# The inverse deviation of a layer norm spread by two fp32r products, and the router's bias added on VectorE

### What does this kernel compute?

```python
# x: 64 clips x 375 frames x 128; 46 patches of 16 frames, stride 8; all float32
h = tokens(x)                                        # einsum of patches with W, plus b
h = h + attention(layernorm(h)) @ w_out + b_out      # 8 heads of 16, over the 46 tokens of a clip
n = layernorm(h)                                     # (x - mean) / sqrt(var + 1e-5)
logits = n @ router_w + router_b                     # 64 experts
top_w, top_idx = top_k(softmax(logits), 42)
comb = scatter(softmax(top_w), top_idx)
h = h + sum over e of comb[:, e] * (gelu(n @ w1[e] + b1[e]) @ w2[e] + b2[e])
```

### Which lines change?

In the mixed turns the spread becomes two fp32r products that add up in PSUM. GpSimd splits the inverse deviation into a high part (rounded to fp32r) and a low part (the rest) and builds a diagonal of each, in buffers that both norms share. The spreads behind the mixed turns stay as they were. The router's bias is loaded onto all partitions and added by VectorE to the logits as it reads them from PSUM; the product of a row of ones with the bias goes. A copy of the ones in fp32r is made by GpSimd at the start, and TensorE waits for it.

```diff
-                     (rb_sb[:, :], router_b.rearrange("(a e) -> a e", a=1)),
+                     (rb_sb[:, :], router_b.rearrange("(a e) -> a e", a=1).to_broadcast([P, E])),
...
+            def invert_halves(n, a, l, other, m):
+
+                pool.wait_ge(l["ve"], n + 1)
+                pool.tensor_tensor(inv[0:PN, a + 1, :], inv[0:PN, a, :], minus_half[0:PN, :], ALU.pow).then_inc(l["inv"], 1)
+                pool.wait_ge(l["inv"], 3 * n + 1)
+                pool.tensor_copy(inv_hi[0:PN, :], inv[0:PN, a + 1, :]).then_inc(l["inv"], 1)
+                pool.wait_ge(l["inv"], 3 * n + 2)
+                pool.tensor_tensor(inv_lo[0:PN, :], inv[0:PN, a + 1, :], inv_hi[0:PN, :].bitcast(F32), ALU.subtract).then_inc(l["inv"], 1)
+                pool.wait_ge(l["inv"], 3 * n + 3)
+                if n:
+                    pool.wait_ge(l["wide"], n)
+                if m:
+                    pool.wait_ge(other["wide"], m)
+                for half, part in ((diag_hi, inv_hi), (diag_lo, inv_lo)):
+                    pool.tensor_tensor(half[0:PN, :].rearrange("p (a n) -> p a n", a=GP),
+                                       ident[0:PN, 0:PN].rearrange("p (a n) -> p a n", a=1).to_broadcast([PN, GP, PN]),
+                                       part[0:PN, :].bitcast(F32).rearrange("p (a n) -> p a n", n=1).to_broadcast([PN, GP, PN]),
+                                       ALU.mult).then_inc(l["diag"], 1)
+
             pool.memset(q_st[:, :, :, :], 0.0).then_inc(at_s["zero"], 1)
+            pool.tensor_copy(ones_r[:, :], ones_sq[:, :]).then_inc(s_centring, 1)
...
                     for g in due(t, pos, "invert"):
-                        invert(g, 2, l2, norm_buffers(g)[1])
+                        invert_halves(g, 2, l2, ln, min(g + 3, GROUPS - 1))
                     if pos == 1 and first_norm(t) is not None:
-                        invert(first_norm(t), 0, ln, diag)
+                        invert_halves(first_norm(t), 0, ln, l2, max(first_norm(t) - 2, 0))
...
+            def spread_halves(n, l, bank):
+
+                pe.wait_ge(l["diag"], 2 * n + 2)
+                pe.matmul(ps[:, bank, 0:GN], ones_r[0:PN, :], diag_lo[0:PN, :], start=True, stop=False)
+                pe.matmul(ps[:, bank, 0:GN], ones_r[0:PN, :], diag_hi[0:PN, :], start=False, stop=True).then_inc(l["wide"], 1)
...
-                pe.matmul(out, ones_row[:, :], rb_sb[:, :].rearrange("p (a e) -> p a e", a=1)
-                          .to_broadcast([1, RT, E]), start=True, stop=False, skip_group_check=True)
                 for k, at_col in enumerate(rt_cols):
                     mm = pe.matmul(out[:, k * E:(k + 1) * E], norm_buffers(g)[2][:, at_col:at_col + P], rw_sb[:, :],
-                                   start=False, stop=(k == RT - 1), skip_group_check=True)
+                                   start=True, stop=True)
...
                     for g in due(t, pos, "spread"):
-                        second_spread(g)
+                        spread_halves(g, l2, LN_BANK)
...
                     if pos == 3 and first_norm(t) is not None:
-                        spread(first_norm(t), ln, LN_BANK, diag)
+                        spread_halves(first_norm(t), ln, LN_BANK)
...
                     dve.wait_ge(r_s["lg"], g + 1)
-                    chain(g, 1, dve.reduce_max(rmax, scores, AX_X))
-                    dve.tensor_tensor(rp, scores, wide(rmax), ALU.subtract).then_inc(r_s["sub"], 1)
+                    chain(g, 1, dve.tensor_tensor(rp, scores, rb_sb[:, :].rearrange("p (t e) -> p t e", t=1)
+                                                  .to_broadcast([P, RT, E]), ALU.add))
+                    chain(g, 2, dve.reduce_max(rmax, rp, AX_X))
+                    dve.tensor_tensor(rp, rp, wide(rmax), ALU.subtract).then_inc(r_s["sub"], 1)
```

More of the change, by code:

```diff
@@ L48, in audio_tower @@
     LASTDROP = DROP - 8 * (ROUNDS - 1)
-    ROUTE_STEPS = 2 * ROUNDS + 7
+    ROUTE_STEPS = 2 * ROUNDS + 8
     comb_dram = nc.dram_tensor("comb_scratch", (E, TOK), F32).ap()
@@ L64, in audio_tower @@
         ones_mean = sb("ones_mean", [P, P])
-        ones_row = sb("ones_row", [1, P])
         centring = sb("centring", [P, P])
@@ L74, in audio_tower @@
         rw_sb = sb("rw_sb", [P, E])
-        rb_sb = sb("rb_sb", [1, E])
+        rb_sb = sb("rb_sb", [P, E])
         b1_raw = sb("b1_raw", [P, P])
@@ L88, in audio_tower @@
         inv = sb("inv", [P, 4, GP])
+        inv_hi = sb("inv_hi", [P, GP], F32R)
+        inv_lo = sb("inv_lo", [P, GP], F32R)
+        diag_hi = sb("diag_hi", [P, GN], F32R)
+        diag_lo = sb("diag_lo", [P, GN], F32R)
+        ones_r = sb("ones_r", [P, P], F32R)
         minus_half = sb("minus_half", [P, GP])
@@ L251, in due, with halved @@
             return [g] if (t - at) % 2 == 0 and pos == where and 0 <= g < GROUPS else []
+        def halved(n, l):
+            return min(n, GROUPS - 1 if l is ln else LAST_MIXED + 1)
         block = ctx.enter_context(nc.Block())
@@ L334, in _ @@
             pool.memset(ones_mean[:, :], 1.0 / D).then_inc(s_const, 1)
-            pool.memset(ones_row[:, :], 1.0).then_inc(s_const, 1)
             pool.memset(eps_cols[:, :], EPS).then_inc(s_const, 1)
@@ L340, in _ @@
             pool.memset(zeros2[:, :], 0.0).then_inc(s_const, 1)
-            pool.wait_ge(s_const, 7)
+            pool.wait_ge(s_const, 6)
             pool.affine_select(out=head_mask[:, :], in_=head_mask[:, :], compare_op=ALU.is_ge, fill=0.0, base=0,
                                pattern=[[-HD, HEADS]], channel_multiplier=1).then_inc(s_const, 1)
-            pool.wait_ge(s_const, 8)
+            pool.wait_ge(s_const, 7)
             pool.affine_select(out=head_mask[:, :], in_=head_mask[:, :], compare_op=ALU.is_ge, fill=0.0, base=HD - 1,
                                pattern=[[HD, HEADS]], channel_multiplier=-1).then_inc(s_const, 1)
-            pool.wait_ge(s_const, 9)
+            pool.wait_ge(s_const, 8)
             def invert(n, a, l, diag):
@@ L353, in invert @@
                 pool.tensor_tensor(inv[0:PN, a + 1, :], inv[0:PN, a, :], minus_half[0:PN, :], ALU.pow).then_inc(l["inv"], 1)
-                pool.wait_ge(l["inv"], n + 1)
+                pool.wait_ge(l["inv"], n + 1 + 2 * halved(n, l))
                 pool.tensor_tensor(diag[0:PN, :].rearrange("p (a n) -> p a n", a=GP),
@@ L385, in mask @@
                 if i == 0:
-                    pool.wait_ge(s_const, 10)
+                    pool.wait_ge(s_const, 9)
                 pool.wait_ge(at_s["k"], i + 1)
@@ L517, in variance @@
                 mm.then_inc(l["var"], 1)
+            def spread_halves(n, l, bank):
+                pe.wait_ge(l["diag"], 2 * n + 2)
+                pe.matmul(ps[:, bank, 0:GN], ones_r[0:PN, :], diag_lo[0:PN, :], start=True, stop=False)
+                pe.matmul(ps[:, bank, 0:GN], ones_r[0:PN, :], diag_hi[0:PN, :], start=False, stop=True).then_inc(l["wide"], 1)
             def spread(n, l, bank, diag):
-                pe.wait_ge(l["diag"], n + 1)
+                pe.wait_ge(l["diag"], n + 1 + halved(n, l))
                 pe.matmul(ps[:, bank, 0:GN], ones_sq[0:PN, :], diag[0:PN, :], start=True, stop=True).then_inc(l["wide"], 1)
@@ L526, in _ @@
             pe.wait_ge(s_wt_lo, 4)
-            pe.wait_ge(s_centring, 1)
+            pe.wait_ge(s_centring, 2)
             def unit(t, k):
@@ L1065, in _ @@
             dve.wait_ge(s_ident, 2)
-            dve.wait_ge(s_const, 9)
+            dve.wait_ge(s_const, 8)
             dve.tensor_tensor(centring[:, :], ident[:, :], ones_mean[:, :], ALU.subtract).then_inc(s_centring, 1)
@@ L1127, in route @@
                     dve.wait_ge(r_s["lg"], g + 1)
-                    chain(g, 1, dve.reduce_max(rmax, scores, AX_X))
-                    dve.tensor_tensor(rp, scores, wide(rmax), ALU.subtract).then_inc(r_s["sub"], 1)
+                    chain(g, 1, dve.tensor_tensor(rp, scores, rb_sb[:, :].rearrange("p (t e) -> p t e", t=1)
+                                                  .to_broadcast([P, RT, E]), ALU.add))
+                    chain(g, 2, dve.reduce_max(rmax, rp, AX_X))
+                    dve.tensor_tensor(rp, rp, wide(rmax), ALU.subtract).then_inc(r_s["sub"], 1)
                 if q == 1:
                     dve.wait_ge(r_s["act"], g + 1)
-                    chain(g, 2, dve.reduce_sum(rsum, rp, AX_X))
-                    chain(g, 3, dve.reciprocal(rinv, rsum))
+                    chain(g, 3, dve.reduce_sum(rsum, rp, AX_X))
+                    chain(g, 4, dve.reciprocal(rinv, rsum))
                     dve.wait_ge(r_s["neg"], g + 1)
                     dve.tensor_scalar(rneg, rinv, -1.0, None, ALU.mult).then_inc(r_s["inv"], 1)
-                    search(g, 0, 4)
+                    search(g, 0, 5)
                 if q == 2:
-                    search(g, 1, 6)
+                    search(g, 1, 7)
                 if q == 3:
-                    search(g, 2, 8)
+                    search(g, 2, 9)
                     dve.wait_ge(r_s["ex"], g + 1)
```

(6 more changed lines are left out.)

### What did one profiled run look like?

How to read it: one execution, slowest core, us unless ns; L and a number is a source line. 1 busy time by engine, 2 the same in 40 slices (tenths; PEclk the granted TensorE clock), 3 DMA queues, 4 the chain that set the end, 5 groups by cost and what they waited for, 6 DMA issues and landing times.

```text
span 1300.6 us, 21744 instructions
## 1 busy us (share of the span) xinstructions
PE 1258.7 (97%) x6828; PEld 1042.2 (80%) x6828; DVE 1105.6 (85%) x1350; ACT 955.5 (73%) x1453; POOL 329.2 (25%) x290
## 2 busy tenths in 40 slices
PE   6999996699999999999999999999999999999998
PEld 6888884468888888888888888888888888888886
DVE  3457775479999999999999999999999999999997
ACT  3456654368887888878888778888788887888876
POOL 2334443212222222222222222222222222222220
PEclk8999997599999999999999999999999999999999
DMA  8322100233333323333333333333333333333321
GB/s 192 83 72 61 37 2 1 81 99 110 109 109 109 109 109 109 109 109 112 111 112 116 111 115 113 118 114 113 112 111 109 109 109 109 109 109 109 109 101 47
DMA packets 44850, 129.69 MB, mean 100 GB/s; under 512 B 4818, under 2 KB 32786, under 8 KB 36754
## 3 DMA queue, kind: packets, MB, share of 16 engines
q1 hardware_dynamic: 44566, 128.49, 30.0%
q10 hardware_dynamic: 252, 0.77, 0.3%
HBM read 126.98 MB, written 2.26 MB: 99 GB/s over the span
## 4 chain that ended last, share of the span: by engine, by line
PE 92%; DVE 3%; DMA 1%; POOL 1%; issue 1%; ACT 1%; SPq 0%; DVEq 0%; ACTq 0%; POOLq 0%
PE ps L756 14%; PE ps L746 13%; PE ps L747 13%; PE ps L745 13%; PE ps L758 13%; PE ps L757 13%; PE ps L484 2%; PE ps L500 2%; PE ps L501 1%; PE ps L502 1%; PE ps L585 1%; PE ps L522 1%; PE ps L573 1%; PE ps L508 1%; PE ps L515 1%
## 5 line engine op out<-in xcount | busy, mean ns | idle before, releaser
L988 ACT ACTIVATE gbuf<-ps,b_col 128x512 f32<-128x512 f32 (+1 forms) x768 | 512.3, 667 | 200.3 <-PE ps L747 200.0
L1229 DVE TENSOR_TENSOR gbuf<-gbuf,cbuf 128x1024 f32<-128x1024 f32 (+1 forms) x384 | 512.2, 1334 | 70.9 <-ACT gbuf L988 59.0
L1236 DVE TENSOR_TENSOR parts_lo<-gbuf,parts_hi 128x1024 fp32r<-128x1024 f32 (+1 forms) x384 | 475.2, 1238 | 6.1 <-ACT parts_hi L997 6.1
L997 ACT ACTIVATE parts_hi<-gbuf 128x1024 fp32r<-128x1024 f32 (+1 forms) x384 | 390.0, 1016 | 5.6 <-DVE gbuf L1229 5.6
L756 PE MATMUL ps<-parts_lo,w_hi 128*128 128x512 f32 (+1 forms) x768 | 300.2, 391 | 1.4 <-DVE parts_lo L1236 1.2
L745 PE MATMUL ps<-x_lo,w_hi 128*128 128x512 f32 (+1 forms) x768 | 293.9, 383 | 3.6 <-ACT gbuf L988 3.5
L746 PE MATMUL ps<-x_hi,w_lo 128*128 128x512 f32 (+1 forms) x768 | 295.4, 385 | 0.0
L747 PE MATMUL ps<-x_hi,w_hi 128*128 128x512 f32 (+1 forms) x768 | 294.7, 384 | 0.0
L758 PE MATMUL ps<-parts_hi,w_hi 128*128 128x512 f32 (+1 forms) x768 | 293.6, 382 | 0.0
L757 PE MATMUL ps<-parts_hi,w_lo 128*128 128x512 f32 (+1 forms) x768 | 292.8, 381 | 0.0
L373 POOL TENSOR_TENSOR pool_tick<-eps_cols 128x1 f32<-128x1 f32 x62 | 12.1, 195 | 766.4 <-PE ps L758 766.4
(11 more groups left out here) (131 smaller groups left out, 854.1 us busy)
## 6 DMA issues: line engine op xcount, KB each, us to landing
cbuf<-comb_scratch SPq DMA_DIRECT2D x62, 1472.0 KB, 6.4
w_raw<-in_L_ffn_w SPq DMA_DIRECT2D x128, 128.0 KB, 5.9
gbuf<-in_x SPq DMA_DIRECT2D x30, 256.0 KB
gbuf<-in_x SPq DMA_DIRECT2D x30, 112.0 KB
cbuf<-comb_scratch SPq DMA_DIRECT2D x4, 512.0 KB, 4.9
out_y<-cbuf SPq DMA_DIRECT2D x5, 256.0 KB, 2.8
W_raw<-in_L_tok_W SPq DMA_DIRECT2D x1, 1024.0 KB, 6.0
cbuf<-comb_scratch SPq DMA_DIRECT2D x2, 448.0 KB, 4.3
```

Source lines behind the costliest of these rows:

```text
L988: act.activation(gbuf[:, gs, s:s + m], ps[:, 6 + t % 2, 0:m], ACT.Gelu, bias=b1_col[:, b, :]).then_inc(gelu_done, 1)
L997: act.activation(g_hi[:, gs, s:s + n], gbuf[:, gs, s:s + n], ACT.Copy).then_inc(hi_done, 1)
L1229: dve.tensor_tensor(gbuf[:, gs, s:s + n], gbuf[:, gs, s:s + n], cbuf[:, cs, s:s + n], ALU.mult).then_inc(mul_done, 1)
L1236: dve.tensor_tensor(g_lo[:, gs, s:s + n], gbuf[:, gs, s:s + n], g_hi[:, gs, s:s + n].bitcast(F32), ALU.subtract).then_inc(lo_done, 1)
```

### How long did it take before?

| | |
|---|---|
| median of three runs | 1301.58 us |
| the profiled execution's own time | 1302.34 us |
| its span in the profile | 1300.6 us |
| TensorE busy | 1258.7 us, 97% |
| VectorE busy | 1105.6 us, 85% |
| ScalarE busy | 955.5 us, 73% |
| GpSimd busy | 329.2 us, 25% |
| chain that ended last, TensorE's share | 92% |
| mean granted TensorE clock | 0.979 |

### Faster or slower?

The kernel needs nearly the same time, 0.22% more.

The changed kernel takes 1305.03 us (median of 13 runs, 1304.21 to 1306.08), against 1302.01 us (13 runs, 1299.30 to 1304.19) for the kernel before: a ratio of 1.0022, 95% interval 1.0014 to 1.0030, about 3 us slower (1.8 to 3.9). The profiled execution itself took 1304.40 us, with a span of 1302.3 us.

The account below looks back on a forecast made before the run. TensorE was taken to bound the kernel in the mixed turns. Savings of 3.2 us (spreads) and 2.5 us (bias), together 5.7, stood against about 8 us lost waiting for GpSimd: some 2 us slower, 1303.4 us, within 1299.5 to 1307.0.

Parts of the forecast that it names:

- TensorE sets the end in the mixed turns: In the mixed turns the chain of waits runs almost wholly through TensorE's matmuls; what stretches or shortens its stream moves the end.
- The wait ahead of the second norm's spread: GpSimd's added 1.3 to 1.6 us against 0.13 us slack makes TensorE wait, five times: about 8 us lost.
- the way to the other side: GpSimd's short operations and mask come early enough to hide half of the wait; savings stand, at 1299.5 us.
- Saving of the spreads: On TensorE, fp32r pairs at 0.35 us replace fp32 spreads at 0.62: about 0.27 us each, 12 spreads, 3.2 us.
- the first norm's slack: Ahead of the first norm's spread, GpSimd was read as having slack enough for its longer chain; no size given.
- Saving of the bias product: Five 0.52 us products in mixed turns and one just behind go, VectorE's extra pass off the chain: about 2.5 us saved.
- The sum: For the whole kernel, 8 us lost less 5.7 saved: some 2 us slower, 1303.4 us.

### Why was the prediction right?

The change was forecast to make the kernel 2 us slower, at 1303.4 us within 1299.5 to 1307.0. It became 3 us slower, 1305.03 us. The main cause is the one forecast: in the mixed turns TensorE waits for GpSimd's longer chain ahead of the second norm's spread. With the second norm's five spreads alone put back to one fp32 product the kernel took 1299.48 us; with that spread only moved behind two other steps of TensorE's list it took 1299.50 us. But saving and loss were each forecast almost 2 us too large, and that these errors cancelled is luck.

**TensorE sets the end in the mixed turns: held for the kernel before.** Its share of the chain was 92%. In the changed kernel its busy time fell by 5.8 us while the kernel got slower, because the time came back as waiting: 5.6 us ahead of the second norm's five spreads and 1.0 us ahead of two of the first norm's.

**The wait ahead of the second norm's spread: held, somewhat too large.** The forecast read a slack of 0.13 us and 1.3 to 1.6 us of added GpSimd work: a copy and a subtraction estimated at 0.2 us each plus handover, and a second diagonal of 0.80 us. The trace of the changed kernel has 0.18, 0.20 and 0.80 us, and 1.28 us more from the power's start to the last diagonal. The power still starts where GpSimd's mask ends, so the way to the other side, in which half of the wait was hidden, did not come. TensorE stood still for 1.02 to 1.33 us at the five places, where 1.2 to 1.5 us plus the 0.27 us saved were forecast. With this wait each pair of mixed turns, measured from one group's router product to the next group's, was 0.98 us longer (24.81 against 23.83 us with these spreads put back). Times five that is 4.9 us. The forecast took 8 us, of which about 1.4 us (five times 0.27) only gave back a saving counted elsewhere, so 6.7 us net. The Trainium skill's GPSIMD Engine Reference, section 3.1 (Elementwise — side-by-side cycle accounting), gives about 2.6 cycles for an element of a two-input operation on this engine. At the 1.2 GHz that its accounting uses, 368 columns make an estimated 0.80 us, and the trace agrees with 0.80 us for each diagonal.

**Saving of the spreads, 0.27 us each, twelve times, 3.2 us: failed, by the first norm's slack.** The forecast priced a pair of fp32r products at 0.35 us, from a run of six equal ones, against 0.62 us for the fp32 product. It read the first norm's slack as enough, without measuring it. The price holds where the diagonal comes early. In the kernel before, the first norm's seven diagonals stood ready 0.53 to 1.90 us before their spreads. The added 1.28 us leaves something at the two places with 1.9 us. One of them, in the changed kernel:

```profile
56.76 0.80 POOL L382 TENSOR_TENSOR diag_lo<-ident,inv_lo 92x368 fp32r<-92x368 f32 x1
58.01 0.19 PEld L549 LDWEIGHTS ps<-diag_lo,ones_r 92*128 92x128 f32 x1
58.18 0.33 PE L549 MATMUL ps<-diag_lo,ones_r 92*128 92x368 f32 x1
58.52 0.48 PE L639 MATMUL ps<-cbuf,wout_sb 128*128 128x184 f32 x2
```

The weights (the ones) are loaded during the product before, and the pair takes 0.34 us up to the next step. Elsewhere the slack is used up or nearly so. One such place, in the kernel before, where the slack was 1.28 us, and then in the changed one:

```profile
125.27 0.80 POOL L355 TENSOR_TENSOR gbuf<-ident,inv 92x368 f32<-92x368 f32 x1
127.35 0.78 PE L522 MATMUL ps<-gbuf,ones_sq 92*128 92x368 f32 x2
```

```profile
127.81 0.80 POOL L382 TENSOR_TENSOR diag_lo<-ident,inv_lo 92x368 fp32r<-92x368 f32 x1
128.66 0.19 PEld L549 LDWEIGHTS ps<-diag_lo,ones_r 92*128 92x128 f32 x1 [0.19 <-POOL diag_lo L382]
128.66 0.43 PE L549 MATMUL ps<-diag_lo,ones_r 92*128 92x368 f32 x1
```

Now the load of the weights starts only 0.05 us after the diagonal is done, together with the product, and the pair takes 0.44 us: 0.18 us saved. At the two places whose slack was shortest (0.53 and 1.01 us) TensorE stands still for 0.69 and 0.28 us, more than the pair saves. The seven halved spreads of the first norm saved nothing that could be measured: 1299.48 us with them, 1299.09 us with the bias's move alone.

**Saving of the bias product, about 2.5 us, with VectorE's new pass off the chain: the size came out, the reason only in part.** With the bias's move alone the kernel took 1299.09 us against 1301.78, 2.7 us less; by the interval of the ratio it is 0.7 to 3.4 us. The router's step on TensorE lost 0.70 us and not 0.52, since the products behind the bias's also took less of the stream without it (0.63 us against 0.81). Against that, the pass of VectorE is on the chain in two of the four pairs of turns that the profiles let one measure: the residual stands behind it in VectorE's list, the next projection waits 0.26 us for the residual, and the pair gained only 0.33 us. In a third pair other work of TensorE covers the wait, and it gained 0.62 us. The four pairs together gained 1.5 us (96.05 to 94.51 us). Another 1.5 us was already there at the first router product (90.31 against 91.76 us), of which 0.52 us is that group's own bias product; the rest is not explained, and single profiles don't settle it.

**The sum.** 5.7 us saved and 8 us lost were forecast. That sum gives 2.3 us, while the forecast's 1303.4 us lies only 1.8 us above the kernel before. Without the 1.4 us that stand on both sides, it is 4.3 us against 6.7 us. The runs show a gain of 2.7 us from the bias, about nothing from the first norm, and a loss of about 5 us from the second norm. Of the three outcomes, "within 0.2%" was given the largest chance (0.46) and "slower by over 0.2%" 0.38. The measured 0.22% lies just in the second, and its interval of 0.14% to 0.30% does not tell the two apart.

### What carries over to other kernels?

When work moves from a full engine to an idle one, the idle engine's share of busy time says nothing; what counts is the slack at each place where the full engine picks up the result, and it has to be read for every such place. Here it was 0.13 us ahead of one norm's product and 0.53 to 1.90 us ahead of the other's, for an added 1.28 us. If the slack is too short, look first for independent work in the waiting engine's own list that can run ahead of the wait: moving one step behind 1.25 us of other work recovered 5.5 us here. And when a product leaves the bounding engine, see whether the operation that replaces it now stands between two of that engine's steps: an added 0.37 us on VectorE took back about half of the gain wherever no other work of TensorE covered it.

### What did the runs show of the hardware?

GpSimd took 1.00 us for a power of four columns, longer than the 0.80 us for a product of 368 columns, and 0.18 to 0.20 us for a copy or a subtraction of the same four columns; 0.07 to 0.08 us lay between dependent steps.

A product of 368 columns in fp32, two instructions in the trace, took 0.62 us from start to start. For a pair in fp32r it depended on the load of the first product's weights. Where this load ran during the product before (58.01 us, the product at 58.18), the first took 0.17 us until the second could start. Where load and product started together (128.66 us), it took 0.28 us. The second took 0.16 to 0.17 us, so the pair cost 0.34 or 0.44 us. The weights were the ones, ready long before. Still, ahead of five of the first norm's seven spreads in the changed kernel, their load started only 0.05 us after GpSimd had finished the low diagonal, the operand that streams through. In TensorE's list the wait for the diagonal stands ahead of the product, and it held back the weights too.
